# Routing moved out of the first attention, and pipelined per batch ahead of the dispatches in both expert layers

## The chip, the cores and the metric

The kernel runs on one core of one Trainium2 chip. The metric is the device time of one execution in microseconds (us), the median over runs of the same program. The kernel before was timed three times: 1424.43 us median (1423.7 to 1424.96). Smaller is better.

## The reference

A two-layer transformer forward pass over x of shape 4 batches x 512 tokens x 256, all in float32. Each of the four blocks is added to x after a layer norm of its input.

```python
x = x + attn_a(layernorm(x))      # 16 heads of 16, rotary, per-head layernorm of q and k, (q.k)**4 causal, out projection
x = x + ffn(layernorm(x))
x = x + attn_b(layernorm(x))      # 16 heads of 16, causal softmax, out projection
x = x + ffn(layernorm(x))         # the same expert weights as above

def ffn(flat):                    # 2048 tokens, 32 experts of 128 hidden units, 4 experts per token, 1 shared expert
    logits = flat @ router_w.T
    scores = sqrt(softplus(logits))
    idx = top_k(scores + expert_bias, 4)
    topv = scores[idx] / (sum(scores[idx]) + 1e-20)
    out = sum over the 4 chosen experts of topv * swiglu_e(flat)   # silu(clip(x Wg)) * clip(x Wu) @ Wd
    return out + swiglu_shared(flat)
```

## The kernel before

**Stages.** The program is a chain of blocks with a barrier of all engines between them: the first attention (`attention_a`), the first expert layer (`experts`, tag mix_a), the second attention (`attention_b`), the second expert layer (`experts`, tag mix_b), and the store. A batch is 512 tokens, held as 4 tiles of 128 tokens; x stays in SBUF (`X_sb`) throughout. There are 16 tiles in all.

**The first attention** is a list of slots written out by hand (`for slot in SLOTS`). Each engine walks the same slots in order and does what is due. Each batch has 24 units of score and weighted sum (slot u computes the scores of unit u in `score`, L788, and the weighted sum of unit u-3 in `weigh`, L803). Between the units the four tiles of the next batch are projected (L729, L738, L746, L755), and the finished tiles go through the out projection (`turn_z` L765, `project_out` L774, added to x at L970). PSUM banks 6 and 7 are each shared by several of these small jobs, so PE waits there until the last user has been read (`bank6_read`, `bank7_read`).

**Routing** is the class `Routing`. For a chunk of tiles it takes the layer norm (L193 to L226, result in `rows`), transposes each tile on PE (`turn`, L234), copies it with ScalarE (`evict`, L255, into `xr`), multiplies by the router (`logit`, L262), computes sqrt(softplus) with ScalarE functions of three different tables and some VectorE steps (`exponent`, `one_more`, `logarithm`, `softplus`, `root`), finds the top 4 experts on VectorE (`top_experts`, mask at L333), ranks the tokens of each expert with small matmuls (`ranks`, L341 to L347, copied out at L356), turns the ranks into row numbers of a table in HBM (`positions`, ends with L374) and computes the weights (`weights`, L381 to L388). Then GpSimd sends each tile's rows to the table with one indirect DMA per tile and choice (`send`, L399): 16 tiles x 4 choices = 64 dispatches per layer.

In the kernel before, 14 of the 16 tiles of the first layer are routed inside the slots of the first attention (tiles 0 to 3, 4 to 7, 8 to 11, and 12, 13), at slots listed in `turn_at`; 32 of the 64 dispatches are issued there as well. The last two tiles are routed in `experts`, which issues the other 32 dispatches. In the second layer all 16 tiles are routed inside `experts`.

**An expert layer** starts with a prologue of rounds, one batch per round: routing of a batch, the ranks, positions and weights of the batch before, transposes of the four tiles for the shared expert (`turn_tile`, L1786, copied at L1875), and the shared expert itself (`shared_up` L1797, `shared_hidden` L2011 to L2018, `shared_down` L1811, `shared_add` L2025). So in the prologue each tile is transposed twice, once for the router and once for the shared expert. A plan of 96 expert tiles is made (`make_plan`, `take_plan`). When all 64 dispatches have landed, SyncE starts to load the dispatched rows (L1637), two expert tiles (a pair) at a time. The loop over 48 pairs transposes the rows (L1657), does the up projection (L1667), clip (L1721), sigmoid (L1707), gate and hidden (L1726, L1733), transposes (L1685), the down projection (L1676), and scatters the results with indirect DMAs (L1777). At the end the four results of each token are read back and added with the weights (L2078).

**The fill.** Rows of the table that no token uses must hold finite numbers, so the table (65,536 rows of 1056 bytes, 69.2 MB) is overwritten during the first attention: 128 DMAs from a buffer `zero` of 132 numbers per partition, in pieces of 528 bytes, behind the load of the expert weights `Wgu`, on SyncE's queue.

## Time and profile before

| what | us |
|---|---|
| median of 3 runs | 1424.43 |
| profiled execution, whole time | 1426.63 |
| profiled execution, span from first to last instruction | 1424.7 |
| first attention, 0 to 405.68 | 405.7 |
| first expert layer, up to the first transpose of the loop over pairs (469.64) | 64.0 |
| second expert layer, from its first instruction (1061.78) to the same transpose (1214.90) | 153.1 |

Busy shares of the span: PE 74%, DVE (VectorE) 54%, PE weight loads 50%, ACT (ScalarE) 41%, POOL (GpSimd) 31%. The profiled execution is 1.9 us longer than its span; that is what lies around the first and the last instruction. A share is an average over stages with different limits, so each stage has to be read by itself: which engine is busy there, and what the others wait for. In the rows below a line number (L234) is a line of the kernel before; "[2.00 <-PE ps L262]" at the end of a row says that the engine sat idle for 2.00 us before it and what released it.

### The profile page before, as it was taken

Reading aid. Unit: us, or ns where it says so; the run is one execution under the profiler, and the core shown is the slowest. Engines: PE = TensorE matmul, PEld = TensorE weight load, DVE = VectorE, ACT = ScalarE, POOL = GpSimd, SP = SyncE. Lnnn points to the kernel's source line nnn. Section 1 sums busy time; section 2 is a strip of 40 time slices with the busy share of each in tenths; the row PEclk is TensorE's granted clock in tenths of the full one; section 3 lists DMA queues with packets and bytes.
Section 4 is the critical chain, followed back from the end, with each engine's and each line's share of the span. In section 5 each row is a group of like instructions: output and inputs, shape, how many; then the busy total and the mean of one; then the engine's idle time right before and its main releaser. Section 6 shows DMA issues by size and latency. Waiting matters only on the chain. (4 is left out here: it accounts for less than half of the span.)

```text
span 1424.7 us, 23502 instructions
## 1 busy us (share of the span) xinstructions
PE 1052.9 (74%) x6880; PEld 709.9 (50%) x6880; DVE 769.5 (54%) x2449; ACT 585.7 (41%) x1100; POOL 441.7 (31%) x470
## 2 busy tenths in 40 slices
PE   4798989888736899970659869698662564899960
PEld 2444445444423788860435536356331432788850
DVE  4656455737455566648572633726314565466647
ACT  2464455536631355530416436064342440355530
POOL 1212111443444256651302002020000457266650
PEclk8797776867659999995789989899785566899995
DMA  9999999999743254426000000000011122444426
GB/s 363 208 207 208 209 202 210 216 215 214 168 179 96 83 148 147 149 60 254 1 4 1 1 3 2 3 0 1 3 70 54 61 80 103 123 144 149 147 76 264
DMA packets 188214, 171.92 MB, mean 121 GB/s; under 512 B 14050, under 2 KB 174770, under 8 KB 187580
## 3 DMA queue, kind: packets, MB, share of 16 engines
q1 hardware_dynamic: 172744, 136.43, 39.1%
q0 software_dynamic: 15360, 34.13, 7.1%
q8 instruction: 55, 0.90, 0.3%
q14 instruction: 55, 0.45, 0.1%
HBM read 64.91 MB, written 113.97 MB: 126 GB/s over the span
## 5 line engine op out<-in xcount | busy, mean ns | idle before, releaser
L598 ACT ACTIVATE s_a_sb<-ps 128x1024 f32<-128x1024 f32 x96 | 84.4, 883 | 113.1 <-PE ps L788 112.9
L788 PE MATMUL ps<-qT_a_sb,kT_a_sb 32*128 32x256 f32 (+1 forms) x768 | 121.1, 444 | 8.4 <-ACT kT_a_sb L650 5.1
L1777 POOL DMA_INDIRECT results<-rows_ra_sb,toi_mix_a_sb x96 | 94.1, 980 | 96.1 <-ACT rows_ra_sb L1714 78.3
L1777 POOL DMA_INDIRECT results<-rows_rb_sb,toi_mix_b_sb x96 | 94.7, 986 | 80.1 <-ACT rows_rb_sb L1714 60.6
L1288 ACT ACTIVATE pr_b_sb<-ps 128x1024 f32<-128x1024 f32 x96 | 84.2, 882 | 63.6 <-PE ps L1408 51.6
L556 POOL TENSOR_SCALAR_AFFINE_SELECT s_a_sb<-s_a_sb 128x512 f32<-128x512 f32 x64 | 48.9, 765 | 189.6 <-ACT s_a_sb L598 189.3
L953 DVE TENSOR_TENSOR pr_a_sb<-s_a_sb 128x1024 f32<-128x1024 f32 x64 | 62.0, 968 | 80.7 <-POOL s_a_sb L556 79.9
L788 PEld LDWEIGHTS ps<-qT_a_sb,kT_a_sb 32*128 32x128 f32 x768 | 75.1, 226 | 42.4 <-issue 29.3
L1507 DVE TENSOR_REDUCE nm_b_sb<-ps 128x2 f32<-128x256 f32 (+3 forms) x128 | 94.1, 814 | 1.1 <-PE ps L1383 1.1
L1667 PE MATMUL ps<-Wgu_sb,xT_mix_b_sb 128*128 x384 | 92.6, 385 | 0.0
L1667 PE MATMUL ps<-Wgu_sb,xT_mix_a_sb 128*128 x384 | 91.8, 382 | 0.0
L399 POOL DMA_INDIRECT dispatched<-rows_rb_sb,posi_rb_sb x64 | 62.4, 976 | 84.2 <-issue 72.6
L1207 POOL TENSOR_TENSOR qk_b_sb<-qk_b_sb,stk_b_sb 128x512 f32<-128x512 f32 x16 | 18.6, 1163 | 221.5 <-ACT stk_b_sb L1259 221.5
L1405 PE MATMUL ps<-st_b_sb 99*128 99x256 bf16 (+1 forms) x384 | 69.5, 276 | 22.5 <-issue 11.4
L1381 PE MATMUL ps<-st_b_sb 96*128 96x128 bf16 (+3 forms) x256 | 62.6, 304 | 20.3 <-DVE nm_b_sb L1507 14.1
L399 POOL DMA_INDIRECT dispatched<-rows_ra_sb,posi_ra_sb x64 | 70.0, 1094 | 18.2 <-issue 16.7
L1667 PEld LDWEIGHTS ps<-Wgu_sb,xT_mix_b_sb 128*128 128x128 f32 x384 | 70.3, 193 | 7.8
L1667 PEld LDWEIGHTS ps<-Wgu_sb,xT_mix_a_sb 128*128 128x128 f32 x384 | 70.0, 192 | 7.7
L803 PE MATMUL ps<-pr_a_sb,Vs_a_sb 128*32 128x256 f32 (+1 forms) x768 | 67.7, 434 | 1.4 <-DVE z_a_sb L965 0.8
L1721 DVE TENSOR_SCALAR gu_mix_b_sb<-ps 128x512 f32<-128x512 f32 x48 | 33.2, 692 | 58.3 <-PE ps L1667 58.3
L1721 DVE TENSOR_SCALAR gu_mix_a_sb<-ps 128x512 f32<-128x512 f32 x48 | 33.2, 692 | 58.1 <-PE ps L1667 58.1
L1405 PEld LDWEIGHTS ps<-st_b_sb 99*128 99x128 bf16 x384 | 38.1, 104 | 50.5 <-issue 33.4
(371 smaller groups left out, 2411.4 us busy)
## 6 DMA issues: line engine op xcount, KB each, us to landing
dispatched<-zero_a_sb SPq DMA_DIRECT2D x128, 528.0 KB, 9.7
xs_mix_a_sb<-dispatched SPq DMA_DIRECT2D x96, 132.0 KB
xs_mix_b_sb<-dispatched SPq DMA_DIRECT2D x96, 132.0 KB
Wgu_sb<-gate_up SPq DMA_DIRECT2D x1, 8448.0 KB, 25.4
Wd_mix_a_sb<-down SPq DMA_DIRECT2D x1, 4224.0 KB, 14.5
Wd_mix_b_sb<-down SPq DMA_DIRECT2D x1, 4224.0 KB, 12.7
xT_all_mix_a_sb<-results SPq DMA_DIRECT2D x8, 512.0 KB, 6.7
rows_ra_sb<-results SPq DMA_DIRECT2D x8, 512.0 KB, 7.2
```

The lines of the kernel that those rows point to most:

```text
L399: pool.indirect_dma_start(self.xs_d, bass.IndirectOffsetOnAxis(ap=self.posi[:, t, k:k + 1], axis=0), self.rows[:, t, :], None).then_inc(se ...
L598: act.activation(s2[:, u % 3, :, 0:w], scores[u % 2][:, :, 0:w], ACT.Square).then_inc(s_read, 1)
L788: mm = pe.matmul(scores[u % 2][:, i, 0:w], kT[r:r + 32, b % 2, chunk, i % 2, mt * P:(mt + 1) * P], qT[r:r + 32, b % 2, chunk, qc * 256 + o ...
L803: mm = pe.matmul(oacc[c % 2][32 * i:32 * i + 32, off:off + w], Vs[:, b % 2, mt, 4 * g + i, :], pr[:, u % 3, i, 0:w], start=(mt == 0), stop ...
L953: v.tensor_tensor(pr[:, u % 3, :, 0:w], s, s, ALU.mult).then_inc(pD_ready, 1)
L1288: act.activation(pr[:, (u - 1) % 3, :, 0:w], src, ACT.Exp).then_inc(p_ready, 1)
L1381: pe.matmul(ps[:, bank, 0:(j + 1) * P], st[0:KS, 0, h, j * P:(j + 1) * P], st[0:KS, 1, h, 0:(j + 1) * P], start=True, stop=False)
L1405: mm = pe.matmul(scores[(u - 1) % 2][:, i, 0:w], st[0:KR, 1, h, mt * P:(mt + 1) * P], st[0:KR, 0, h, qc * 256 + off:qc * 256 + off + w], s ...
L1507: v.tensor_reduce(nm[:, j, 2 * hp:2 * hp + 2], ps[:, bank:bank + 2, 0:(j + 1) * P], AX.X, ALU.max, negate=True).then_inc(m_read, 1)
L1667: mm = pe.matmul(p_gu[p % 2][:, i, :], xT[:, p % 2, i, c, :], up[i][c], start=(c == 0), stop=(c == 1))
L1721: v.tensor_scalar(gu[:, p % 2], p_gu[p % 2], CLIP, -CLIP, ALU.min, ALU.max).then_inc(t_clip, 1)
L1777: pool.indirect_dma_start(y_d, CLS(ap=toi[:, p % RING, i:i + 1], axis=0), ys[:, p % RING, i, :], None, bounds_check=NRES - 1, oob_is_err=F ...
```

## The change

1. The first attention no longer routes. Its slots hold only attention work; the out projection of a tile comes 6 slots after the transpose of z instead of 1 slot (batches 0 to 2), z is double buffered, and q and k are buffered for four tiles rather than two.
2. `experts` routes all 16 tiles in both layers. All 64 dispatches of each layer are issued there.
3. The rounds are ordered anew. Norms of batches 0 and 1 come first, then per round b: logarithm, root and top 4 of batch b, transposes, copies, logits and exponent of batch b+1, ranks and positions of batch b, norm of batch b+2. The shared expert runs two and three rounds behind (`L_HID`, `L_ADD`).
4. Each tile is transposed once. `turn` and `evict` are gone; the logits read the copy that the shared expert uses (`xT_all`).
5. The weights (`r.weights`) are computed inside the loop over pairs, at steps 8, 14, 20 and 26.
6. Router and bias are loaded ahead of the down-projection weights `Wd`, and VectorE waits for them only after the first two norms.
7. The fill consists of 4 DMAs in pieces of 4224 bytes, read from the attention's own weights (any finite numbers will do), ahead of the load of `Wgu`.

The core of the diff:

```diff
@@ attention_a, the slots
-        out_at = [NU * b + d for b in range(NB)
-                  for d in ((20, 26, 32, 38) if b < NB - 2 else (20, 26, 30, 31) if b < NB - 1 else (14, 15, 30, 31))]
-        y_at = [NU * b + d for b in range(NB)
-                for d in ((21, 27, 33, 39) if b < NB - 2 else (21, 27, 32, 33) if b < NB - 1 else (16, 17, 32, 33))]
-        routed = [r.chunk(0, TJ), r.chunk(TJ, TJ), r.chunk(2 * TJ, TJ), r.chunk(3 * TJ, 2)]
-        turn_at = [43, 45, 47, 49, 67, 69, 71, 73, 85, 86, 88, 89, 93, 94]
...
+        out_at = [NU * b + d for b in range(NB) for d in ((20, 26, 32, 38) if b < NB - 1 else (20, 22, 30, 31))]
+        y_at = [NU * b + d for b in range(NB) for d in ((26, 32, 38, 44) if b < NB - 1 else (23, 25, 32, 33))]
@@ attention_a, SyncE
-            sp.wait_ge(zero_ready, 1)
-            blank = r.xs_d[0:E * REG, :].rearrange("(e w p n) (s c) -> w e p (n s) c", e=E, w=NB, p=P, s=2)
-            none = zero[:, :].rearrange("p (n c) -> p n c", n=1).broadcast_to((P, 2 * TJ, ROW // 2))
-            for b in range(NB):
-                for e in range(E):
-                    sp.dma_start(blank[b, e], none).then_inc(sb["filled"][b], 16)
+            sp.wait_ge(w_in, 16)
+            some = wqkv[:, :, :].rearrange("p c n -> p (c n)")[:, 0:TJ * ROW].rearrange("p (e c) -> p e c", e=1)
+            table = xs_d.rearrange("(e w p n) c -> w p e (n c)", e=E, w=NB, p=P)
+            for b in range(NB):
+                sp.dma_start(table[b], some.broadcast_to((P, E, TJ * ROW))).then_inc(sb["filled"], 16)
@@ experts, SyncE
+            r.load(sp)
             sp.dma_start(Wd[:, :, :], down_d).then_inc(wd_in, 16)
-            if 0 in left:
-                r.load(sp)
@@ experts, ScalarE
+            for b in range(2):
+                r.deviation(act, b)
+            for n in range(TJ):
+                keep_tile(act, n)
+            r.exponent(act, 0)
             for b in range(ROUNDS):
                 if b < NB:
+                    r.logarithm(act, b)
+                    r.root(act, b)
+                if b + 1 < NB:
+                    for n in range(TJ * (b + 1), TJ * (b + 2)):
+                        keep_tile(act, n)
+                    r.exponent(act, b + 1)
+                if b < NB:
+                    r.take_ranks(act, b)
+                if b + 2 < NB:
+                    r.deviation(act, b + 2)
+                if 0 <= b - L_HID < NB:
+                    act.wait_ge(clipped, b - L_HID + 1)
                     act.activation(s_sg[:, :], s_gu[:, 0, :], ACT.Sigmoid).then_inc(sig_ready, 1)
@@ experts, TensorE
+                if b + 1 < NB:
+                    for n in range(TJ * (b + 1), TJ * (b + 2)):
+                        turn_tile(pe, n)
+                    logits(pe, b + 1)
+                if b < NB:
+                    pe.wait_ge(r.lg_ready, 2 * min(b + 2, NB))
+                    r.ranks(pe, b)
+                if 0 <= b - L_HID < NB:
+                    shared_up(pe, b - L_HID)
+                if 0 <= b - L_ADD < NB:
+                    shared_down(pe, b - L_ADD)
@@ experts, VectorE
+            for b in range(2):
+                norm(b)
+            r.one_more(v, 0)
+            v.wait_ge(r.in_ready, 32)
             for b in range(ROUNDS):
+                if b < NB:
+                    r.softplus(v, b)
+                    r.top_experts(v, b)
+                if b + 1 < NB:
+                    r.one_more(v, b + 1)
+                if b < NB:
+                    r.positions(v, b)
+                if b == PLAN - 1:
+                    make_plan()
+                if b + 2 < NB:
+                    norm(b + 2)
...
+                for b in [b for b in range(NB) if WEIGH_AT[b] == p]:
+                    r.weights(v, b)
```

What stands in the engines' rows at three places. The first is PE in the first attention, near the end of batch 1 (`rows_ra` is the normed tile, `xr_ra` its transposed copy, `z_a` the attention output). Before:

```order
L803 MATMUL ps<-pr_a_sb,Vs_a_sb 32x256 x4
L812 MATMUL ps<-const_sb,oT_a_sb 128x128 x2
L765 MATMUL ps<-const_sb,z_a_sb 128x128 x2
L788 MATMUL ps<-qT_a_sb,kT_a_sb 128x256 x4
L803 MATMUL ps<-pr_a_sb,Vs_a_sb 32x256 x4
L774 MATMUL ps<-wout_a_sb,zT_a_sb 128x256 x2
L234 MATMUL ps<-const_sb,rows_ra_sb 128x128 x2
L262 MATMUL ps<-router_ra_sb,xr_ra_sb 128x32 x2
L788 MATMUL ps<-qT_a_sb,kT_a_sb 128x256 x4
```

and now, at the same place:

```order
L734 MATMUL ps<-pr_a_sb,Vs_a_sb 32x256 x4
L743 MATMUL ps<-const_sb,oT_a_sb 128x128 x2
L694 MATMUL ps<-const_sb,z_a_sb 128x128 x2
L705 MATMUL ps<-wout_a_sb,zT_a_sb 128x256 x2
L719 MATMUL ps<-qT_a_sb,kT_a_sb 128x256 x4
L734 MATMUL ps<-pr_a_sb,Vs_a_sb 32x256 x4
L719 MATMUL ps<-qT_a_sb,kT_a_sb 128x256 x4
```

The two routing rows between the units are gone, and the out projection now takes a z tile that was transposed 6 slots earlier.

The second is ScalarE at the start of the second expert layer (`rrstd` norm, `xr` and `xT_all` the copies of transposed tiles, `lg`, `ex`, `ln`, `score` the steps to the scores). Before:

```order
L275 ACTIVATE ex_rb_sb<-ex_rb_sb 128x128
L1875 ACTIVATE xT_all_mix_b_sb<-ps 128x2x128 x4
L293 ACT_TABLE_LOAD
L293 ACTIVATE ln_rb_sb<-plus_rb_sb 128x128
L309 ACT_TABLE_LOAD
L309 ACTIVATE score_rb_sb<-plus_rb_sb 128x128
L210 ACTIVATE rrstd_rb_sb<-rmv_rb_sb 128x4
L255 ACTIVATE xr_rb_sb<-ps 128x256 x4
L271 ACTIVATE lg_rb_sb<-ps 128x128
```

and now:

```order
L247 ACTIVATE ex_mix_b_sb<-ex_mix_b_sb 128x128
L265 ACT_TABLE_LOAD
L265 ACTIVATE ln_mix_b_sb<-plus_mix_b_sb 128x128
L281 ACT_TABLE_LOAD
L281 ACTIVATE score_mix_b_sb<-plus_mix_b_sb 128x128
L1684 ACTIVATE xT_all_mix_b_sb<-ps 128x2x128 x4
L243 ACTIVATE lg_mix_b_sb<-ps 128x128
```

The copies for the shared expert no longer stand between the exponent and the logarithm, and the next batch's norm no longer stands between its scores and the next copies.

The third is VectorE in the loop over pairs, at step 14 (`toi` the scatter rows, `sg` and `h` the gate and hidden values). Now:

```order
L1662 TENSOR_TENSOR toi_mix_b_sb<-tom_mix_b_sb,beyond_mix_b_sb 128x2
L354 TENSOR_TENSOR prod_mix_b_sb<-hot_mix_b_sb,score_mix_b_sb 128x128 x4
L357 TENSOR_REDUCE picked_mix_b_sb<-prod_mix_b_sb 128x16
L358 TENSOR_REDUCE total_mix_b_sb<-picked_mix_b_sb 128x4
L359 TENSOR_SCALAR total_mix_b_sb<-total_mix_b_sb 128x4
L360 RECIPROCAL total_mix_b_sb<-total_mix_b_sb 128x4
L361 TENSOR_TENSOR weight_mix_b_sb<-picked_mix_b_sb,total_mix_b_sb 128x16
L1619 TENSOR_TENSOR sg_mix_b_sb<-sg_mix_b_sb,gu_mix_b_sb 128x256
```

Before, `toi` was followed directly by `sg` at every step. The same six rows stand at steps 8, 20 and 26, in both layers.

## Rows read from the trace of the kernel before

**Rows 1.** Windows (us, busy: PE PEld DVE ACT POOL, clock, DMA, GB/s); second prologue.

```profile
1061.78:1214.90 153.12, 68.08 (x233) 43.46 (x233) 76.82 (x309) 43.17 (x81) 63.06 (x68) 0.61 0.24 87
```

**Rows 2.** Lines of PE in 0 to 406: busy us, mean ns, idle before.

```profile
L262 PE MATMUL ps<-router_ra_sb,xr_ra_sb 128*128 128x32 f32 x56 | 11.6, 341 | 8.5 <-ACT xr_ra_sb L255 7.9 <-issue 0.6
L234 PE MATMUL ps<-const_sb,rows_ra_sb 128*128 128x128 f32 x28 | 7.2, 348 | 11.7 <-ACT xT_a_sb L620 6.7 <-DVE rows_ra_sb L226 2.8 <-issue 2.2
L341 PE MATMUL ps<-mask_ra_sb,before_bf_sb 128*128 128x128 bf16 (+1 forms) x4 | 0.9, 230 | 6.9 <-DVE mask_ra_sb L333 6.5 <-issue 0.4
```

**Rows 3.** Windows of the first attention, in batches of 24 units; and of DMA.

```profile
39.00:111.60 72.60, 59.64 (x438) 32.66 (x442) 43.32 (x97) 41.57 (x74) 17.54 (x20) 0.84 1.23 207
97.50:111.60 14.10, 13.50 (x114) 7.56 (x116) 9.26 (x27) 11.40 (x21) 2.65 (x4) 1.00 1.19 204
179.20:206.75 27.55, 23.31 (x128) 12.93 (x130) 14.10 (x40) 12.89 (x24) 3.61 (x6) 0.69 1.01 210
274.80:302.40 27.60, 23.20 (x128) 12.93 (x130) 11.93 (x25) 12.67 (x23) 9.98 (x11) 0.69 0.98 212
302.40:381.30 78.90, 66.00 (x480) 38.90 (x480) 40.08 (x121) 46.35 (x76) 40.70 (x39) 0.75 1.03 224
381.30:405.68 24.38, 10.50 (x58) 6.08 (x57) 18.21 (x84) 8.58 (x17) 0.88 (x2) 0.50 0.01 4
8.00:20.00 12.00, 8.05 (x20) 4.09 (x20) 5.54 (x12) 2.05 (x5) 1.93 (x2) 1.00 1.09 408
```

**Rows 4.** Timeline of the first attention's tail: start us, us, engine line.

```profile
398.06 0.21 PE L341 MATMUL ps<-mask_ra_sb,before_bf_sb 128*128 128x64 bf16 x1 [3.38 <-DVE mask_ra_sb L333]
...
398.39 2.04 PE L774 MATMUL ps<-wout_a_sb,zT_a_sb 128*128 128x256 f32 x4
```

**Rows 5.** Timeline of the start of the second expert layer.

```profile
1075.01 1.40 DVE L193 BATCH_NORM_STATS2 rstats_rb_sb<-X_sb 128x6 f32<-128x256 f32 x4 [14.19 <-DMA bias_rb_sb<-bias]
...
1082.91 1.38 DVE L226 TENSOR_SCALAR rows_rb_sb<-X_sb,rmv_rb_sb,rrstd_rb_sb 128x256 f32<-128x256 f32 x4
...
1087.38 1.91 PE L262 MATMUL ps<-router_rb_sb,xr_rb_sb 128*128 128x32 f32 x8 [0.47 <-ACT xr_rb_sb L255]
...
1089.33 0.28 ACT L271 ACTIVATE lg_rb_sb<-ps 128x128 f32<-128x128 f32 x1 [2.00 <-PE ps L262]
...
1091.26 0.31 ACT L275 ACTIVATE ex_rb_sb<-ex_rb_sb 128x128 f32<-128x128 f32 x1
...
1095.13 1.28 ACT L309 ACT_TABLE_LOAD   x1
...
1096.43 0.31 ACT L309 ACTIVATE score_rb_sb<-plus_rb_sb 128x128 f32<-128x128 f32 x1
...
1099.53 1.02 DVE L333 TENSOR_REDUCE mask_rb_sb<-hot_rb_sb 128x128 bf16<-128x512 f32 x1
...
1115.51 0.17 DVE L374 CAST posi_rb_sb<-posf_rb_sb 128x16 int32<-128x16 f32 x1
```

**Rows 6.** Timeline of dispatches in the second expert layer, and PE's first load.

```profile
1116.51 1.05 POOL L399 DMA_INDIRECT dispatched<-rows_rb_sb,posi_rb_sb  x1 [54.02 <-issue]
...
1168.33 0.96 POOL L399 DMA_INDIRECT dispatched<-rows_rb_sb,posi_rb_sb  x1 [6.58 <-DVE posi_rb_sb L374]
...
1208.20 0.96 POOL L399 DMA_INDIRECT dispatched<-rows_rb_sb,posi_rb_sb  x1 [0.30 <-issue]
1214.90 1.12 PE L1657 MATMUL ps<-const_sb,xs_mix_b_sb 128*128 128x128 f32 x4 [11.54 <-DMA xs_mix_b_sb<-dispatched]
```

**Rows 7.** Timeline: weights in the second prologue, and one step of the loop.

```profile
1115.59 0.89 DVE L381 TENSOR_TENSOR prod_rb_sb<-hot_rb_sb,score_rb_sb 128x128 f32<-128x128 f32 x4
...
1117.86 0.21 DVE L388 TENSOR_TENSOR weight_rb_sb<-picked_rb_sb,total_rb_sb 128x16 f32<-128x16 f32 x1
...
1258.97 0.42 DVE L1733 TENSOR_TENSOR h_mix_b_sb<-sg_mix_b_sb,gu_mix_b_sb 128x256 f32<-128x256 f32 x1
...
1261.24 0.38 PE L1685 MATMUL ps<-const_sb,h_mix_b_sb 128*128 128x128 f32 x2
```

337 lines of the change are left out of this document (98 added, 239 removed).

## The prediction, as recorded before the changed kernel ran

> **What bounds the kernel now.** I began with the page's 40 slices and then read windows, stage by stage, because one share over the whole span mixes stages with different limits. In the first attention no engine is full, but PE is the one with most to do: 59.64 us of 72.60 in batch 0 [rows 3]. So I read PE's lines there, with the idle time before each: the three costliest routing lines are busy 11.6 + 7.2 + 0.9 = 19.7 us and stand idle 8.5 + 11.7 + 6.9 = 27.1 us, together 46.8 us of PE's time [rows 2]. The second expert prologue is the opposite: in 153.12 us no engine is busy for more than half, VectorE most with 76.82, and the clock granted to PE is 0.61 [rows 1]. It is a chain, so the timeline has to be followed: VectorE begins with a wait of 14.19 us for the bias [rows 5], the first dispatch is issued at 1116.51, 54.7 after the stage's start at 1061.78, the batches then follow 25.9 apart ((1168.33 - 1116.51) / 2), with GpSimd waiting 6.58 before the last batch, and PE's first load of the loop is 6.7 after the last dispatch [rows 6]. The loop is not bound by VectorE, which must only deliver the hidden values in time for PE [rows 7].
>
> **First attention.** What stands between units costs more than its own busy time, so I compare equal pieces. The last six units of batch 0, with no routing, took 14.10 us; those of batches 1 and 2, with four routed tiles, 27.55 and 27.60 [rows 3]. They also hold an out projection, which stays: 2.04 us of matmul at a low clock [rows 4], and I give it 4.4 with its transpose and waits. 27.6 - 14.1 - 4.4 = 9.1 each, 18.2 for two batches. The tail: PE waits for the mask 3.38 us just before the last out projection [rows 4], 6.5 in all [rows 2]; that projection ends at 400.4, its addition near 400.9, and the stage at 405.68 [rows 3], because the positions of the last tiles are still computed: 6.5 + 4.8 = 11.3, say 11.4. Batch 3: of PE's 46.8 us, 18.2 and 11.4 are spoken for, 17.2 is left; I take 14, as part of a removed wait returns as another (z, the masks of the scores). Sum 18.2 + 14 + 11.4 = 44. Lower bound: the tail alone, 11.4. Upper bound: batches 1 and 2 (95.2 and 95.7 long by the bounds of the windows in [rows 3]) at batch 0's 72.6 plus 8 for out projections save 29.6, batch 3 at the pace of batch 0's last units 14.5, the tail 11.4: 56.
>
> **The fill** reads and writes in longer pieces. Its 69.2 MB at the present 207 GB/s are 334 us; at the 408 GB/s of the stretch in which the weights are loaded they are 170 [rows 3]. Both end before the attention does (near 362), and the weights behind it are first used by the shared expert of `experts`, later still. I take 0. Worst case: at 207 GB/s it ends near 343, the 8.4 MB of weights another 41 us later, near 384; `shared_up` stands over 50 us behind the first norm, so even that is hidden.
>
> **The prologue of experts, now the same in both layers.** Let S be VectorE's start, 0.3 us after the barrier (the wait for the bias now stands behind two norms, and router and bias are loaded ahead of `Wd`, so it costs nothing). Two norms: from 1075.01 to 1082.91 + 1.38 is 9.3 [rows 5]. The four transposes and copies of batch 0 run beside norm 1, since norm 0 is complete earlier. Its logits: 1.91 for two tiles, 3.8 for four, of which part is beside the copies; S + 12.5. Then logits to exponent 1089.33 to 1091.57, 2.3: S + 14.8. Logarithm with its table 1.6, softplus 0.65, root with its table 1.6 (1095.13 to 1096.74), less some overlap of the load: S + 18.0. Top 4 to mask: 1096.7 to 1100.5, 3.8: S + 21.8. Then the ranks stand behind the transposes and logits of batch 1 on PE, an order that costs some 4 us; ranks copied S + 26.4, positions about 2.8, first dispatch S + 29.7. Before, it was 54.7 after the start, 40.5 without the bias wait, and there two chunks' norms, copies for the shared expert and tile-wise waits stood ahead.
>
> The dispatches then set the pace if each next batch's positions come within 20.6 us. Spacing of dispatches in a row: (1208.20 - 1168.33) / 31 = 1.286 us [rows 6]. VectorE's whole work in the old prologue, 76.82 [rows 1], less the weights that leave (1115.59 to 1118.07, 2.48 each [rows 7]) is 66.9, or 16.7 per batch; my walk along the chain of a round (two table loads, top 4, next logits, exponent, ranks, positions, norm) also gives 16.9. It is under 20.6, so GpSimd never starves: last dispatch at S + 29.7 + 63 x 1.286 = S + 110.7, first load of the loop 6.7 later, S + 117.4, or 117.7 after the barrier. The last shared expert ends about 3.5 us before that, so it hides, narrowly. First layer: 117.7 against 64.0, +53.7. Second: 117.7 against 153.1, -35.4. Together +18.3. Bounds on the first dispatch are ± 5 us, which counts twice; on the pace, 20.6 per batch below and the old 25.9 above, which gives the rival.
>
> A round changes ScalarE's table four times, two of them on its chain ahead of top 4. The load took 1.28 us (1095.13), and the function started 0.02 after its end (1096.43) [rows 5], so I count 1.3 each. The Trainium skill (ScalarE: Activation LUTs, What ACT_TABLE_LOAD costs) gives 1283 ns and a drain of about 1380 ns, 2.66 us per change of set. By its figures, an estimate, a round is 22.4 us and no longer hidden by the dispatches. The trace shows the first figure and nothing of the second.
>
> **Weights in the loop.** 2.48 us of VectorE [rows 7] at steps 8, 14, 20, 26 in both layers, ahead of gate and hidden. Hidden normally ends at 1258.97 + 0.42 = 1259.39 and PE turns it at 1261.24 [rows 7]: slack 1.85. So 2.48 - 1.85 = 0.6 us stall, times 8 = 5. Bounds: 0, where PE's slack is larger, and 8 x 2.48 = 20, where nothing hides it.
>
> **Sum.** -44 + 53.7 - 35.4 + 5 = -20.7. The profiled execution has span 1424.7 and whole time 1426.63; after, span 1404.0 and whole time 1405.9. The median of the runs before, 1424.43, is 0.3 under that span, so the runs after come to 1403.7, say 1404.
>
> **Rivals.**
> *The attention gives back all it can.* For it: batch 0 has no routing and runs at clock 0.84, the others at 0.69 in their last six units [rows 3], so fewer stalls may also raise the clock. Against it: the q, k and out work of batch 3 remains. 56 instead of 44: 1392.
> *The weights stall the loop fully*, 20 instead of 5: 1418. For it: VectorE's operations are strictly in order. Against: the slack of 1.85.
> *The attention saves only its tail, slower.* The waits of routing would be returned by those behind them: the scores' own chain from ScalarE and GpSimd to VectorE. -11.4 + 18.3 + 5 = +12: 1436. It is slower once the attention saves less than 23.3. Against: 14.10 against 27.55 for equal units.
> *The rounds are longer than the dispatches, slower.* The chain from logits to positions crosses four engines, and the old prologue with much the same steps had 25.9. Then each of three gaps costs 25.9 - 20.6 = 5.3, plus the last shared expert late, 17 per layer, 34: 1438. It is slower from a round of 24 us (20.7 / 6 = 3.4 over 20.6). For: transposes, logits and ranks share PE at a low clock. Against: the old round had 2.48 of weights, two sets of transposes and a norm on the chain.
> *A change of table costs twice its load.* With another 1.3 behind each load, where ScalarE's earlier work is not yet out, the round is 16.9 + 4 x 1.3 = 22.1, 1.5 over 20.6 in three gaps, 4.5, and three changes ahead of the first dispatch are 3.9, a shared expert later by 2: some 10.5 per layer, 21 in all, 1425. Against: the 0.02 between load and function [rows 5]. The page named above has this drain.
> *The change doesn't do what it says*: dispatches might run slower while shared matmuls and loads of `Wd` share the DMAs; 1.286 was measured beside such work, so I give it no own chance.
>
> **How the numbers follow.** The forecast (1404) 0.56, its own range 1396 to 1412; full attention gain (1392) 0.22; full stall by the weights (1418) 0.10; only the tail (1436) 0.06; long rounds (1438) 0.04; slow table changes (1425) 0.02. The range leaves out the three slowest cases and some of the low end: 1390 to 1420. A measurement of this kernel can tell about 0.2%, 2.9 us. Faster by more: 0.56 + 0.22 + most of 0.10 less what an error of ± 5 us twice takes, 0.85; within: 0.05; slower: 0.10.
>
> **What would show it.** Attention: the first expert layer begins near 362, batches 1 and 2 last about 86 each. Prologue: first dispatch 30 us after each barrier, no wait for the bias, 64 dispatches without a wait of GpSimd for positions, PE's first load 118 after the barrier in both layers. Loop: PE idle some 0.6 before the transposes of hidden at four steps. Fill: over before 360, above 207 GB/s. I am wrong if the attention ends after 383, if GpSimd waits for positions in later rounds, if the loop waits for the shared expert, or if the fill or `Wgu` is waited for.

## The result and the profile after

The changed kernel takes 1387.68 us in the median of 4 runs (1384.74 to 1389.62); the kernel before took 1424.38 beside it (1423.7 to 1424.96). The ratio is 0.974 (95% interval 0.972 to 0.976): 36.7 us faster. The forecast was 1404 with a range of 1390 to 1420. The direction was right and the size was not: the gain is 1.8 times the one forecast, and the time lies 2.3 us below the range. The profiled execution took 1387.36 with a span of 1385.7. Some executions of a kernel have a first attention some 20 us longer, with one stretch of 68 us at a granted clock of 0.50; neither of the two profiled here is one of them.

By stages, from the profiled execution of each kernel:

| stage | before | after | change | forecast |
|---|---|---|---|---|
| first attention | 405.68 | 323.68 | -82.0 | -44 |
| first expert layer, to the first transpose of its loop | 64.0 | 116.6 | +52.6 | +53.7 |
| its loop and read-back | 201.3 | 216.7 | +15.4 | +2.5 |
| second attention | 390.8 | 389.0 | -1.8 | 0 |
| second expert layer, to the loop | 153.1 | 115.9 | -37.2 | -35.4 |
| its loop and read-back | 209.8 | 223.8 | +14.0 | +2.5 |
| sum | 1424.7 | 1385.7 | -39.0 | -20.7 |

So two terms were far off and had opposite signs: the attention by 38 us, the two loops by 24 us. What stood between them came out within 2 us each.

First the windows of the changed kernel (us, busy of PE, PE's weight load, DVE, ACT and POOL, granted clock, share of the DMA engines, GB/s): the four batches and the tail of the first attention, cut at the same units as in [rows 3], and the two expert prologues, the second of which answers to [rows 1].

```profile
38.90:110.40 71.50, 58.55 (x434) 31.96 (x438) 42.01 (x92) 40.65 (x70) 17.61 (x20) 0.83 1.03 414
110.40:185.40 75.00, 66.62 (x484) 37.36 (x488) 43.86 (x102) 42.86 (x77) 16.82 (x21) 0.84 1.03 418
185.40:257.30 71.90, 63.56 (x484) 36.53 (x487) 41.80 (x85) 42.09 (x72) 16.64 (x20) 0.88 0.21 88
257.30:310.40 53.10, 48.49 (x429) 27.95 (x430) 24.26 (x47) 33.88 (x52) 13.95 (x17) 0.87 0.00 1
310.40:323.68 13.28, 8.59 (x46) 4.35 (x44) 3.90 (x10) 1.82 (x5) 0.64 (x2) 0.75 0.00 0
323.68:440.31 116.63, 56.97 (x200) 38.05 (x200) 68.50 (x273) 36.05 (x64) 63.71 (x68) 0.63 0.31 114
1046.03:1161.90 115.87, 56.79 (x201) 37.93 (x201) 68.48 (x273) 37.33 (x65) 62.99 (x68) 0.64 0.31 115
```

Batch 0 had no routing before either and is as long as it was (72.6 and 71.5). Batches 1 and 2 fell from 95.2 and 95.7 to 75.0 and 71.9, batch 3 from 78.9 to 53.1, the tail from 24.4 to 13.3 [rows 3]. The fill moves 414 GB/s against 207 and is done soon after batch 1. The granted clock of batches 1 and 2 rose from 0.71 and 0.73 to 0.84 and 0.88. Most of the time gained there is in their last six units, which took 27.55 and 27.60 at 0.69 in the kernel before [rows 3]. In the changed kernel:

```profile
171.40:185.40 14.00, 13.52 (x114) 7.61 (x116) 8.81 (x26) 11.42 (x21) 2.79 (x5) 1.00 1.06 438
243.30:257.30 14.00, 13.51 (x114) 7.60 (x117) 7.48 (x15) 11.34 (x20) 2.96 (x4) 1.00 0.01 1
```

The first 18 units of batch 1, where PE had no routing before either, took 67.6 and now 61.0, with the same 372 matmuls at 0.72 and 0.80. That difference is largely scatter between executions. Counted from the scores of the batch's first unit to those of its 19th, it is 67.1 and 60.5, but 64.6 to 66.1 in the six profiles of the experiments below that have the same first attention and the same fill, and 63.9 and 65.0 in the two that vary the kernel before.

Second, the prologues, in the timeline of the changed kernel (start us, duration us, engine, line): the first and the last dispatch of the first expert layer, PE's first transpose of its loop, then the second layer's first instruction of VectorE and its first dispatch.

```profile
352.34 1.17 POOL L370 DMA_INDIRECT dispatched<-rows_mix_a_sb,posi_mix_a_sb  x1 [27.95 <-DVE posi_mix_a_sb L347]
...
433.67 0.96 POOL L370 DMA_INDIRECT dispatched<-rows_mix_a_sb,posi_mix_a_sb  x1 [0.30 <-issue]
...
440.31 1.12 PE L1550 MATMUL ps<-const_sb,xs_mix_a_sb 128*128 128x128 f32 x4 [6.89 <-DMA xs_mix_a_sb<-dispatched]
...
1046.34 1.41 DVE L183 BATCH_NORM_STATS2 rstats_mix_b_sb<-X_sb 128x6 f32<-128x256 f32 x4 [1.26 <-POOL one_e_mix_b_sb L1750]
...
1074.61 1.05 POOL L370 DMA_INDIRECT dispatched<-rows_mix_b_sb,posi_mix_b_sb  x1 [27.87 <-DVE posi_mix_b_sb L347]
```

This answers to [rows 5, 6]. The wait of 14.19 for the bias is gone. The first dispatch comes 28.3 us after VectorE's start (in the second layer 1074.61 - 1046.34, in the first 352.34 - 323.98). GpSimd then waits for positions no more: from the first dispatch to the last it is 433.67 - 352.34 = 81.3, or 1.291 each. The positions of the first two batches of the second layer stand 16.0 apart, well under the 20.6 of a batch's dispatches:

```profile
1073.58 0.17 DVE L347 CAST posi_mix_b_sb<-posf_mix_b_sb 128x16 int32<-128x16 f32 x1
...
1089.60 0.17 DVE L347 CAST posi_mix_b_sb<-posf_mix_b_sb 128x16 int32<-128x16 f32 x1
```

 PE starts its loop 6.6 us after the last dispatch.

Third, the loop. VectorE and PE of the changed kernel around the end of step 8, where the first weights stand (timeline, an engine's rows in order of start). It answers to [rows 7].

```profile
470.59 0.38 PE L1578 MATMUL ps<-const_sb,h_mix_a_sb 128*128 128x128 f32 x2
...
470.81 0.60 PE L1550 MATMUL ps<-const_sb,xs_mix_a_sb 128*128 128x128 f32 x4
470.88 0.89 DVE L354 TENSOR_TENSOR prod_mix_a_sb<-hot_mix_a_sb,score_mix_a_sb 128x128 f32<-128x128 f32 x4
...
473.15 0.17 DVE L361 TENSOR_TENSOR weight_mix_a_sb<-picked_mix_a_sb,total_mix_a_sb 128x16 f32<-128x16 f32 x1
...
473.82 0.43 DVE L1626 TENSOR_TENSOR h_mix_a_sb<-sg_mix_a_sb,gu_mix_a_sb 128x256 f32<-128x256 f32 x1
...
474.30 0.44 PE L1578 MATMUL ps<-const_sb,h_mix_a_sb 128*128 128x128 f32 x2 [0.30 <-DVE h_mix_a_sb L1626]
...
476.29 0.63 PE L1550 MATMUL ps<-const_sb,xs_mix_a_sb 128*128 128x128 f32 x4 [1.55 <-issue]
```

The transposes of hidden (L1578) come at 474.30 where the rhythm of 3.25 would have put them at 473.84: 0.46 late, the stall that was forecast as 0.6. But the next instruction of PE (L1550), which elsewhere follows 0.22 behind, comes 1.99 behind, and its idle time is "issue": no semaphore is the cause. The step lasts 476.29 - 470.81 = 5.48. What PE's own sequencer did in that time shows when the trace is asked for the line in which PE reads from the plan which two experts the pair has (in 474.2 to 476.5):

```profile
L1536 PEldq TENSOR_LOAD <-plan_mix_a_sb x2: 308/372/437, 474.3 to 475.2; - x2
L1536 PEldq FUSED_REGOPS  x2: 151/151/151, 474.7 to 475.7; - x2
```

The reads stand behind the transposes of hidden in PE's order and ahead of L1550. In a step without a wait the sequencer is ahead of the array and they are hidden; here it was held at the wait. (That this is the cause is tested below, by reading the plan earlier.)

In six of the eight weights steps a second loss follows: the step behind it is slow as well, 4.91 to 4.96 us. The transposes and the up projection at step 16 of layer A, which begins at 498.11, and the transposes at step 17:

```profile
498.11 1.09 PE L1550 MATMUL ps<-const_sb,xs_mix_a_sb 128*128 128x128 f32 x4 [1.58 <-issue]
498.99 3.11 PE L1560 MATMUL ps<-Wgu_sb,xT_mix_a_sb 128*128 x8
...
503.02 0.60 PE L1550 MATMUL ps<-const_sb,xs_mix_a_sb 128*128 128x128 f32 x4
```

The same four transposes took 1.09 and 0.60: after the gap PE ran at the lower of its two clocks for most of the step. The granted clock is 0.66 from 498.10 to 503.00 and 1.00 from there to 506.30. Steps with weights cost 2.25 each over 3.25, and those slow ones 1.7: 4 x 2.25 + 3 x 1.7 = 14.1 in each layer, which is the whole change of the second loop and all but 1.3 of the first.

### The profile page after: what moved, and what is told of

Its sections match the earlier page's. It is cut to its first block and busy times, and to the rows that moved or that the text cites. A ratio compares the mean times of both kernels' runs of the same rounds, so it can differ in the third digit from the quotient of the medians.

```text
span 1385.7 us, 22989 instructions
## 1 busy us (share of the span) xinstructions
PE 1015.9 (73%) x6816; PEld 694.6 (50%) x6816; DVE 760.3 (55%) x2422; ACT 571.9 (41%) x1061; POOL 434.7 (31%) x469
## 5 line engine op out<-in xcount | busy, mean ns | idle before, releaser
L1670 POOL DMA_INDIRECT results<-rows_mix_b_sb,toi_mix_b_sb x96 | 94.5, 984 | 93.5 <-ACT rows_mix_b_sb L1607 74.9
L1670 POOL DMA_INDIRECT results<-rows_mix_a_sb,toi_mix_a_sb x96 | 94.0, 979 | 95.0 <-ACT rows_mix_a_sb L1607 76.3
L719 PE MATMUL ps<-qT_a_sb,kT_a_sb 32*128 32x256 f32 (+1 forms) x768 | 108.0, 405 | 9.0 <-ACT kT_a_sb L598 5.4
L1560 PE MATMUL ps<-Wgu_sb,xT_mix_a_sb 128*128 x384 | 96.8, 398 | 0.0
L1560 PE MATMUL ps<-Wgu_sb,xT_mix_b_sb 128*128 x384 | 96.1, 396 | 0.0
L719 PEld LDWEIGHTS ps<-qT_a_sb,kT_a_sb 32*128 32x128 f32 x768 | 68.1, 206 | 49.5 <-issue 36.4
L370 POOL DMA_INDIRECT dispatched<-rows_mix_a_sb,posi_mix_a_sb x64 | 63.1, 986 | 47.2 <-DVE posi_mix_a_sb L347 28.0
L1560 PEld LDWEIGHTS ps<-Wgu_sb,xT_mix_a_sb 128*128 128x128 f32 x384 | 73.2, 201 | 8.8
L1273 PE MATMUL ps<-st_b_sb 96*128 96x128 bf16 (+3 forms) x256 | 62.6, 304 | 20.3 <-DVE nm_b_sb L1399 14.1
L370 POOL DMA_INDIRECT dispatched<-rows_mix_b_sb,posi_mix_b_sb x64 | 62.4, 974 | 47.1 <-DVE posi_mix_b_sb L347 27.9
L1560 PEld LDWEIGHTS ps<-Wgu_sb,xT_mix_b_sb 128*128 128x128 f32 x384 | 72.6, 199 | 8.7
L1614 DVE TENSOR_SCALAR gu_mix_a_sb<-ps 128x512 f32<-128x512 f32 x48 | 33.2, 691 | 63.9 <-PE ps L1560 63.9
L734 PE MATMUL ps<-pr_a_sb,Vs_a_sb 128*32 128x256 f32 (+1 forms) x768 | 60.3, 390 | 2.3 <-DVE z_a_sb L880 1.8
```

Of the source, the lines that this page charges most:

```text
L370: pool.indirect_dma_start(self.xs_d, bass.IndirectOffsetOnAxis(ap=self.posi[:, t, k:k + 1], axis=0), self.rows[:, t, :], None).then_inc(se ...
L719: mm = pe.matmul(scores[u % 2][:, i, 0:w], kT[r:r + 32, b % 2, chunk, i % 2, mt * P:(mt + 1) * P], qT[r:r + 32, b % 2, chunk, qc * 256 + o ...
L734: mm = pe.matmul(oacc[c % 2][32 * i:32 * i + 32, off:off + w], Vs[:, b % 2, mt, 4 * g + i, :], pr[:, u % 3, i, 0:w], start=(mt == 0), stop ...
L1273: pe.matmul(ps[:, bank, 0:(j + 1) * P], st[0:KS, 0, h, j * P:(j + 1) * P], st[0:KS, 1, h, 0:(j + 1) * P], start=True, stop=False)
L1560: mm = pe.matmul(p_gu[p % 2][:, i, :], xT[:, p % 2, i, c, :], up[i][c], start=(c == 0), stop=(c == 1))
L1614: v.tensor_scalar(gu[:, p % 2], p_gu[p % 2], CLIP, -CLIP, ALU.min, ALU.max).then_inc(t_clip, 1)
```

## Experiments

The runs fell on several chips, on which the kernel before took 1421 to 1423 or 1462 us (there its fill ended last), so ratios are compared, and differences within one set. Where stages are given, they are from the profiled execution.

### The weights in the loop

**Weights behind the loop.** In the changed kernel:

```diff
-        WEIGH_AT = [8, 14, 20, 26]
+        WEIGH_AT = [NPAIR + L_DOWN - 1] * NB
```

> The changed kernel with the four blocks of weights moved from steps 8, 14, 20, 26 of the loop to its last step, where VectorE then waits some 14 us for the read-back of the results. In the changed kernel a weights step lasts 5.5 us against 3.25 and in six of eight cases the step behind it 4.96, which makes 14.2 in layer A and 13.9 in layer B. Theory L (the blocks cause all of that, and the wait at the end covers 4 x 2.5 = 10): both loops fall back to 209.8 and 201.3 less a little, the whole time to 1387.7 - 28 = 1360. Rival (the slow steps come from something else that changed, such as the clock after the denser prologue): the slow steps stay, 1387. Rival (the read-back's wait does not cover the block): 1360 + 2 x 10 = 1380.

Measured: 1365.34, ratio to the kernel before 0.959 (0.955 to 0.963); a second time, beside the changed kernel on one chip, 1370.37 against 1390.40, ratios 0.963 (0.960 to 0.966) and 0.980 (0.976 to 0.984). The loops take 202.5 and 209.8, to be compared with 201.3 and 209.8 in the kernel before and 216.7 and 223.8 in the changed one. From the fourth step on every step lasts 3.25 to 3.38 again. The four blocks, 10 us together, disappear in VectorE's wait for the read-back. Theory L holds, both rivals fall. This version beats both kernels.

> The changed kernel with the weights in the last step of the loop, beside the changed kernel on one chip. Theory L: 28 us less than it (14.2 in layer A, 13.9 in layer B), ratio to the kernel before near 0.956. Rival: the loop's gain is in part taken back by the read-back, 15 to 20 us.

The loops gained 11.9 and 13.1 on the control's, 25.0 in all; the medians differ by 20.0, since the first attention scatters (328.0 in the control's profile and 348.5 in this one's; more on it below).

**Weights in three pieces**, at three steps in a row (the cutting of `weights` itself is left out here):

```diff
...
-                for b in [b for b in range(NB) if WEIGH_AT[b] == p]:
-                    r.weights(v, b)
+                for b in [b for b in range(NB) if 0 <= p - WEIGH_AT[b] <= 2]:
+                    r.weights(v, b, p - WEIGH_AT[b])
```

> The changed kernel with each block of weights cut into three pieces of 0.9, 0.7 and 0.8 us, at three steps in a row. VectorE idles 1.1 us per step. Theory L (a piece under PE's slack of 1.85 for the hidden values costs nothing): the loops lose their slow steps, 1360. Rival (every microsecond of VectorE in a step moves clip, sigmoid and the copy of hidden, whatever the slack): each piece costs about itself, 8 x 2.4 = 19, so 1380.

Measured: 1374.81, ratio 0.967 (0.964 to 0.971). The loops take 207.0 and 213.9, so of 14 us in each 4 to 6 stay. It lies between the two expectations: a piece shorter than the slack costs less than itself, but not nothing.

**The plan read ahead of the wait.** PE's program in the loop of the changed kernel:

```diff
                 for q in at_step(p, 0):
-                    weights[q] = weights_of(pe, q)
+                    if q == 0:
+                        weights[0] = weights_of(pe, 0)
                     turn_x(pe, q)
...
+                if p + 1 < NPAIR:
+                    weights[p + 1] = weights_of(pe, p + 1)
                 for q in at_step(p, L_TH):
                     turn_h(pe, q)
```

> The changed kernel with PE's reads of the next pair's two expert numbers placed ahead of the transposes of hidden in each step, not behind them. Theory R (in a weights step PE's sequencer is held at the wait for hidden, and the reads, 1.9 us from 474.3 to 476.2, are then exposed): the weights steps fall from 5.5 to about 3.9 (only the stall of 0.6 is left), the slow steps behind them go too, and each loop gains 4 x 1.6 + 3 x 1.7 = 11; 1387.7 - 22 = 1366. Rival (the full 2.25 is carried by VectorE's later clip and ScalarE's later sigmoid and copies): no change, 1387.

Measured: 1369.81, ratio 0.963 (0.960 to 0.966), loops 205.7 and 214.5. A weights step of this kernel on PE, the only change being the order of the reads:

```profile
475.96 0.60 PE L1550 MATMUL ps<-const_sb,xs_mix_a_sb 128*128 128x128 f32 x4
...
479.36 0.44 PE L1578 MATMUL ps<-const_sb,h_mix_a_sb 128*128 128x128 f32 x2 [0.21 <-DVE h_mix_a_sb L1626]
479.63 0.60 PE L1550 MATMUL ps<-const_sb,xs_mix_a_sb 128*128 128x128 f32 x4
...
483.33 0.60 PE L1550 MATMUL ps<-const_sb,xs_mix_a_sb 128*128 128x128 f32 x4
```

The weights stay where they are, and the two steps now last 3.67 and 3.70 instead of 5.48 and up to 4.96; no step is slow. So theory R holds. What stays is 0.4 of stall in each of two steps, 4.4 and 4.7 us for the two loops where 2.5 was forecast; the rest of the loss was the exposed reads and the low clock that followed the longer gap. The rival falls, as VectorE's delay was left as it was.

### The fill

**The fill as before, the rest changed.** The load of `Wgu` is ahead of it again:

```diff
...
-            for b in range(NB):
-                sp.dma_start(table[b], some.broadcast_to((P, E, TJ * ROW))).then_inc(sb["filled"], 16)
+            for b in range(NB):
+                for e in range(E):
+                    sp.dma_start(blank[b, e], some.broadcast_to((P, 2 * TJ, ROW // 2))).then_inc(sb["filled"], 16)
```

> The changed kernel with the fill as before: 128 transfers in pieces of 528 bytes, behind the load of Wgu. Theory C (the first attention gained its extra 38 us from PE's clock once routing's gaps had gone, and the fill has no part): the first attention stays at 323 to 325, the time at 1387; the fill now ends near 343, 20 us after the attention, so the barrier comes at about 344: then 1408. Rival (the shorter fill gives the clock or the memory traffic free): batches 1 and 2 of the attention slow by 5 to 10 us each as well.

Measured: 1446.94, ratio 1.017 (1.014 to 1.020): with the old fill the changed kernel is slower than the kernel before. Windows of the attention's end, columns as above:

```profile
320.00:360.00 40.00, 8.92 (x48) 4.65 (x46) 4.19 (x10) 2.11 (x6) 0.63 (x1) 0.59 1.06 195
360.00:389.00 29.00, 0.00 (x0) 0.00 (x0) 0.00 (x0) 0.00 (x0) 0.00 (x0) 0.50 0.95 171
```

The attention's last addition is at 332, only 3.4 and 5.6 us behind the same one with the weights in pieces and with the plan read early, so the fill slows the compute little, as theory C had it. But the stage ends only at 389, when the fill does, 45 us later than I had written. The profile of the kernel before held this too. SyncE's waits in its first attention (total, times, longest):

```profile
SPq L416 <- PEq L416: 20.1, 1, 20.1
SPq L540 <- DMA dispatched<-zero_a_sb: 10.1, 1, 10.1
```

SyncE waited for the fill first and then 20.1 us for the other engines, so the fill ended at 405.7 - 20.1 = 385.6. I had put it at 343, by dividing 69.2 MB by 207 GB/s from about the start, though it ran behind `Wgu`. Had the fill stayed, the attention could not have ended before 385.6, and of its 82 us only 20 would have been left. The edit that I costed at nothing is what lets the rest count.

### The first attention

Where the 38 us beyond the forecast came from can be read in PE's own lines. The four forms of attention matmul with most time, before and then after (in the whole first attention; busy us, mean ns, idle before):

```profile
L788 PE MATMUL ps<-qT_a_sb,kT_a_sb 32*128 32x256 f32 (+1 forms) x768 | 121.1, 444 | 8.4 <-ACT kT_a_sb L650 5.1 <-ACT s_a_sb L598 3.3
L803 PE MATMUL ps<-pr_a_sb,Vs_a_sb 128*32 128x256 f32 (+1 forms) x768 | 67.7, 434 | 1.4 <-DVE z_a_sb L965 0.8 <-DVE pr_a_sb L953 0.4
L738 PE MATMUL ps<-wqkv_a_sb,xT_a_sb 128*128 128x512 f32 x64 | 45.4, 849 | 4.6 <-ACT kT_a_sb L650 3.7 <-DVE qk_a_sb L910 0.6 <-issue 0.4
L774 PE MATMUL ps<-wout_a_sb,zT_a_sb 128*128 128x256 f32 x64 | 29.5, 610 | 1.0 <-ACT zT_a_sb L663 1.0
```

```profile
L719 PE MATMUL ps<-qT_a_sb,kT_a_sb 32*128 32x256 f32 (+1 forms) x768 | 108.0, 405 | 9.0 <-ACT kT_a_sb L598 5.4 <-ACT s_a_sb L546 3.5
L734 PE MATMUL ps<-pr_a_sb,Vs_a_sb 128*32 128x256 f32 (+1 forms) x768 | 60.3, 390 | 2.3 <-DVE z_a_sb L880 1.8 <-DVE pr_a_sb L868 0.4
L661 PE MATMUL ps<-wqkv_a_sb,xT_a_sb 128*128 128x512 f32 x64 | 38.1, 726 | 4.6 <-ACT kT_a_sb L598 3.7 <-DVE qk_a_sb L825 0.6 <-issue 0.4
L705 PE MATMUL ps<-wout_a_sb,zT_a_sb 128*128 128x256 f32 x64 | 23.3, 501 | 1.3 <-DVE X_sb L885 1.3
```

The counts and shapes are the same; the time is 13.1 + 7.4 + 7.3 + 6.2 = 34.0 less, with the smaller forms about 37. Routing's own lines took 46.8 of PE [rows 2]; 46.8 + 37 is 84, of which 82 reached the end. So the gain is routing's time and again nearly as much in the matmuls that stayed. The granted clock of the stage went from 0.74 to 0.85. What lifted it? Four candidates were tried: the order of the out projection, GpSimd's dispatches, ScalarE's tables, and PE's own gaps. Not tried by themselves: VectorE's routing work (its busy time in the stage fell from 230.6 to 176.7 us) and the additional buffers.

**Out projection in the next slot:**

```diff
-        y_at = [NU * b + d for b in range(NB) for d in ((26, 32, 38, 44) if b < NB - 1 else (23, 25, 32, 33))]
+        y_at = [NU * b + d for b in range(NB) for d in ((21, 27, 33, 39) if b < NB - 1 else (23, 25, 32, 33))]
```

> The changed kernel with the out projection again 1 slot behind the transpose of z in batches 0 to 2, not 6. Theory C (routing's matmuls and waits lowered the clock): the first attention stays within 3 us of 323.7, 1387. Rival O (the order is what the extra gain came from): PE waits for the copy of z at 12 tiles and the attention grows by 10 to 30 us, to 1400 or more.

> The changed kernel with the out projection 1 slot behind the transpose of z, not 6, on the same chip as the changed kernel. Theory C1: a few waits for the copy of z and no more, within 5 us of it. Rival O (the order gave part of the extra gain): 8 to 25 us over it.

Measured: 1397.74 where the kernel before took 1462.40, ratio 0.953 (0.948 to 0.959), with no control on that chip; and again 1398.25 beside the changed kernel's 1391.56, ratios 0.983 (0.981 to 0.985) and 0.978 (0.974 to 0.982), whose intervals overlap. By the medians the order is worth about 7 us, between the two expectations. In the profiled executions it is more: the attention takes 338.1 against 325.4, PE's matmuls in it 284.5 against 269.1, and PE's idle time is no longer (53.6 and 56.3). So a fifth to a third of the 38 comes with the order, by the clock and not by waits of PE.

**The dispatches issued later**, in the kernel before: the three calls that send rows from the first attention are taken out, and the expert layer sends all 64.

```diff
-        unsent = range(2 if left[0] else 0, len(r.chunks))
+        unsent = range(0, len(r.chunks))
```

> The kernel before with the 32 dispatches of the first attention moved into the first expert layer, ahead of the other 32. GpSimd masks the scores, and its 38.5 us of dispatches stood between. Theory C (PE's waits for routing matter, GpSimd's dispatches do not): the attention stays within 5 us of 405.7. Rival G (the masks came late behind the dispatches and PE waited, at a lower clock): the attention falls by 15 to 30 us. The expert layer grows by some 38 us either way: 1424 + 38 = 1462 by C, 1435 to 1445 by G.

**No change of tables**, in the kernel before:

```diff
-        act.activation(self.ln[:, 0:n], self.plus[:, 0:n], ACT.Ln).then_inc(self.ln_ready, 1)
+        act.activation(self.ln[:, 0:n], self.plus[:, 0:n], ACT.Abs if self.tag == 'ra' else ACT.Ln).then_inc(self.ln_ready, 1)
```

and the same for the exponential and the root, so this kernel leaves out the three functions.

> The kernel before with the exponential, logarithm and root of the first layer's routing replaced by absolute values, so that ScalarE changes no table there (other experts are chosen, the count of rows is the same). 12 table loads of 1.28 leave ScalarE in the attention, 15.4 us. Theory C (PE's waits for copies and masks of routing matter most): the attention falls by no more than 5 us. Rival T (ScalarE, late by a table, delays scores and copies): it falls by 15 or more, 1409.

Measured: 1480.18 and 1458.07 where the kernel before took 1462.40, ratios 1.011 (1.007 to 1.014) and 0.997 (0.995 to 0.999). As times these two say little, for on their chip the fill moved 173 GB/s and ended after everything else: the stage ended at 437 and 446. What they tell is where the compute ends. The last positions, of the run with later dispatches and of the run without tables:

```profile
404.31 0.16 DVE L374 CAST posi_ra_sb<-posf_ra_sb 128x8 int32<-128x8 f32 x1
```

```profile
401.28 0.16 DVE L374 CAST posi_ra_sb<-posf_ra_sb 128x8 int32<-128x8 f32 x1
```

In the kernel before the last positions were at 402.6. Neither 38.5 us of GpSimd nor 15.4 of ScalarE's table loads moved the end by more than 2, on another chip, so that as much could hide in the chips' difference but not 15. Rivals G and T, which wanted 15 or more, fall.

**Routing's matmuls, and then their copies.** In the changed kernel, at the old slots (`EXTRA` is the old `turn_at`), on constant data. The first run has only the matmuls. The second also has ScalarE copy the transposes and the matmuls wait for the copy:

```diff
+                for at in [at for at in EXTRA if at == slot]:
+                    wait(pe, xT_ready, issued["xT"])
+                    wait(pe, v_ready, issued["v"])
+                    wait(pe, zT_ready, issued["zT"])
+                    for c in range(2):
+                        pe.transpose(p_xT[:, c * P:(c + 1) * P], wout[:, c, 0:P], ident)
+                for at in [at for at in EXTRA if at + 2 == slot]:
...
+                    for c in range(2):
+                        pe.matmul(p_v[:, 0:E], wout[:, c, 0:P], wout[:, c, P:P + E], start=(c == 0), stop=(c == 1))
```

> The changed kernel with routing's matmuls put back into the first attention at the same 14 slots, reading constant data and read by nobody: 28 transposes and 56 matmuls of 32 columns, no norm, no copy, no wait for one (results unused). Theory C1 (the gaps, not the work, lower the clock): it costs their busy time at the full clock, 6 to 12 us, 1397, and the last six units of batches 1 and 2 stay at clock 1.00. Rival C2 (more matmul work itself makes the throttle grant less): batches 1 and 2 fall to 0.69 to 0.75 again and the attention grows by 25 or more, 1413.

> The changed kernel itself, as the measure for the three that share its chip: each theory expects about 0.974 of the kernel before, or less where the old fill (which ended 385.6 us after the start in the profile of before, and later on a chip with slower transfers) sets the end of the first attention.

> The changed kernel with routing's 28 transposes and 56 matmuls back in the first attention at their old slots, on constant data, nothing reads or waits for them. Theory C1 (gaps lower PE's clock, work does not): 6 to 12 us over the changed kernel on the same chip. Rival C2 (the work itself): 25 or more over it. The run before this gave a first attention of 341 us against 337 for the kernel with the out projection in the next slot on that chip, which speaks for C1.

> As the run before it, and each pair of transposes is now copied by ScalarE and the matmuls read the copy, with the waits that go with it (14 copies of 0.38 us; no norm, no exponent, no masks and no ranks). Theory C1 (the waits open gaps, and these lower the clock in the last six units of batches 1 and 2): the last six units of batches 1 and 2 take 20 or more instead of 14.0 and the attention is longer by 15 to 30 us than without the waits. Rival W (the waits for copies alone do not do it, the chain of masks and ranks is needed): within 8 us of the run before it.

Measured on one chip: changed kernel 1391.56, matmuls alone 1405.76, with copies 1424.21; ratios to the kernel before 0.978 (0.974 to 0.982), 0.986 (0.981 to 0.990) and 1.001 (0.998 to 1.003). The matmuls alone cost 14 (on another chip, without control, 1409.74 at 0.964), the waits for 14 copies another 18. Theory C1 expected 6 to 12 and 15 to 30, rival C2 25 or more for the matmuls, and rival W at most 8 for the copies; W falls. With a part of routing back, no norm, no exponent, no ranks and no dispatch, the changed kernel has lost its whole lead, 33 us. In the profiled executions the attention is 370.5 with copies against 325.4, and the scores, which nothing touched, take 114.1 against 107.7 us. Without the added forms (10.5 + 6.2) PE is busy 285.7 us with copies and 269.1 in its control, 16.6 more. The last six units of batches 1 and 2 take 28.0 and 25.9 again, against 14.5 in the control. But they are not at 1.00 with the matmuls alone either: in the three profiles of that kernel those of batch 1 took 20.1 once (clock 0.92) and 26.6 twice (0.68), with 2.9 us of PE idle each time, and those of batch 2 20.1. So equal idle time comes with a different clock from one execution to the next.

**Gaps and no matmul.** The question with nothing else added to PE: 14 waits of PE, each for a copy that ScalarE makes behind the scores of the slot.

```diff
+                for i in [i for i in range(len(EXTRA)) if EXTRA[i] == slot]:
+                    act.activation(copied[:, i % 2, :], wout[:, 0, :], ACT.Copy).then_inc(e_ready, 1)
...
+                for i in [i for i in range(len(EXTRA)) if EXTRA[i] == slot]:
+                    pe.wait_ge(e_ready, i + 1)
```

> The changed kernel, as the measure for the three others on its chip: about 0.975 of the kernel before.

> The changed kernel with 14 waits of PE at the slots where routing's transposes stood, each for a copy of 256 columns that ScalarE makes behind the scores of the same slot. No matmul is added. Theory G (gaps alone lower the clock): the gaps are some 1.5 us each, 14 x 1.5 = 21, and the same matmuls take 10 to 20 us more than the 270 they take in the changed kernel, so 30 to 40 us in all. Rival N (gaps cost only themselves, or less where they fall into waits that were there): 10 to 21 us, and scores stay at 108 us busy.

> The changed kernel with routing's matmuls on constant data, unread. As measured before, 14 us over the changed kernel. Theory G: of that 14.5 is their busy time, and 10 us are waits for the shared bank; the matmuls that stay take 5 to 10 us more. Rival N: they take as long as in the changed kernel.

Measured on one chip: changed kernel 1390.40, gaps alone 1444.47, matmuls alone 1403.94; ratios 0.980 (0.976 to 0.984), 1.018 (1.015 to 1.020) and 0.987 (0.983 to 0.991). PE's lines with the gaps, in the first attention:

```profile
L724 PE MATMUL ps<-qT_a_sb,kT_a_sb 32*128 32x256 f32 (+1 forms) x768 | 128.4, 466 | 33.4 <-ACT copied_a_sb L636 24.7 <-ACT kT_a_sb L601 5.5 <-ACT s_a_sb L549 3.3
L739 PE MATMUL ps<-pr_a_sb,Vs_a_sb 128*32 128x256 f32 (+1 forms) x768 | 69.7, 444 | 0.4 <-DVE pr_a_sb L875 0.4
```

and the same lines of its control:

```profile
L719 PE MATMUL ps<-qT_a_sb,kT_a_sb 32*128 32x256 f32 (+1 forms) x768 | 108.6, 406 | 8.6 <-ACT kT_a_sb L598 5.0 <-ACT s_a_sb L546 3.5
L734 PE MATMUL ps<-pr_a_sb,Vs_a_sb 128*32 128x256 f32 (+1 forms) x768 | 61.2, 395 | 2.3 <-DVE z_a_sb L880 1.8 <-DVE pr_a_sb L868 0.4
```

The gaps are 24.7 us in all, seen as 12 waits of 0.7 to 3.7. The attention grew from 328.0 to 384.2, by 56, and all of PE's matmuls in it from 271.0 to 308.9, by 38. Two places make up most of that, and they have to be told apart. The first is the last six units of batches 1 and 2, where three of the waits each stand. From the first scores of one unit to those of another, the control and then the kernel with gaps:

```profile
174.65:189.10 14.45, 13.96 (x122) 7.85 (x118) 7.74 (x23) 12.63 (x22) 2.27 (x4) 1.00 1.06 445
245.97:260.44 14.47, 13.98 (x123) 7.86 (x119) 6.69 (x14) 12.55 (x21) 2.98 (x4) 1.00 0.01 1
```

```profile
169.88:196.71 26.83, 21.24 (x123) 11.22 (x119) 10.52 (x30) 14.41 (x26) 3.85 (x5) 0.68 1.04 435
259.26:285.53 26.27, 20.23 (x123) 10.94 (x119) 7.56 (x15) 14.21 (x25) 2.83 (x5) 0.74 0.00 1
```

PE is idle 5.6 and 6.0 us instead of 0.5, and the same matmuls take 7.3 and 6.3 us more, at 0.68 and 0.74 of the clock instead of 1.00. In the kernel before these units take 28.0 and 28.1 by the same cut, and here no matmul is added. So gaps alone lower the clock of what stands around them, as theory G has it, and here cost somewhat more than their own length again. Rival N falls.

The second place is the last batch to the end of the stage: the control, the kernel with gaps, and the kernel with the weights behind the loop, whose first attention is the control's and has no added gap:

```profile
260.44:328.00 67.56, 58.29 (x486) 33.06 (x482) 28.93 (x58) 36.15 (x58) 15.52 (x18) 0.85 0.00 1
```

```profile
285.53:384.20 98.67, 83.91 (x482) 44.41 (x482) 28.98 (x56) 39.28 (x63) 12.58 (x18) 0.60 0.00 1
```

```profile
260.50:348.50 88.00, 80.82 (x486) 43.49 (x482) 29.46 (x58) 37.35 (x58) 12.64 (x19) 0.61 0.00 1
```

The last two have a stretch of 68 us at 0.50 here (293.6 to 361.8 and 263.8 to 331.9), the control has not, though PE was busy 58.29 of its 67.56 us. So 20.4 of the 31.1 us that the gaps' kernel lost in this batch also came without a gap. For the same reason the means of the whole stage prove little: scores of 466 ns and sums of 444 look like the 444 and 434 of the kernel before, but the kernel with the weights behind the loop has 449 and 433. Without that stretch the gaps' price would be some 36 us (an estimate, 56.2 - 20.4), of which the gaps themselves are at most 24.7 and the clock makes up the rest; that is within the 30 to 40 of theory G. Whether gaps also bring such a stretch on is open: all four executions with gaps took 1440.6 to 1448.2, four of the control 1384.6 to 1396.0, and only the profiled ones show their clock.

What is not settled, then, is how the clock is granted from one execution to the next. Up to the start of the last batch, at 260.4 and 260.5, the control and the kernel with the weights behind the loop agree within 0.1 us; the stage then took 328.0 and 348.5. Executions of one set lie 5 to 25 us apart, and medians of the same kernel differ by up to 6 us between sets, so the 20 us of the weights were read from the loops.

So of the 37 us, the clock that the routing's matmuls and copies take (16.6 in a profile) and the order of the out projection (15.4) would make up 32 if they add, which was not tried; the share of each is uncertain by as much as executions differ.

## Why the prediction was wrong, point by point

- **First attention: the term that failed.** The step was "27.6 - 14.1 - 4.4 = 9.1 each", and with it "of PE's 46.8 us, 18.2 and 11.4 are spoken for, 17.2 is left". I treated the ledger of PE's busy and idle time as all there was to give back, and put the matmuls that stay at nothing. They gave 37 us: PE's busy time in the stage fell by 56.9 (323.1 to 266.2), of which 19.7 was routing's own. Gaps hold down the clock of what stands around them, as the last six units with gaps alone showed; the order of the out projection has a part in it too. The 4.4 was also misread: batch 0's last six units, the 14.10, hold an out projection as well,

```profile
103.97 1.13 PE L774 MATMUL ps<-wout_a_sb,zT_a_sb 128*128 128x256 f32 x4
```

so nothing was to be taken off for it, 8.8 us in two batches; these units went to 14.0 and not 18.5. Batch 3 gave 25.8 where I took 14. Batch 2's first 18 units, where I had expected nothing, went from 68.1 to 57.9 (18 of 390 matmuls there had been routing's). The clock was in [rows 3] for every stretch, 0.69 beside 1.00, and I used it only in a rival (1392 at 0.22), and there only up to batch 0's own pace, which batch 3 then beat. The tail was right: 13.3 where 24.4 less 11.4 gives 13.
- **The loops: mechanism right, size wrong.** "2.48 - 1.85 = 0.6 us stall, times 8 = 5". The stall was 0.46. What the sum had at nothing was PE's queue behind the waiting instruction: the reads of the plan (1.5 in each of eight steps) and the clock after the gap (1.7 in six of the eight steps behind). The runs with the plan read early and with the weights behind the loop show both. Measured 29.4 in all, also over the upper bound of 20, which assumed that a delay cannot cost more than itself.
- **The prologues: right.** First dispatch 28.3 after VectorE's start (29.7 forecast), spacing 1.291 (1.286), the loop 116.6 and 115.9 after the barrier (117.7). GpSimd waits for no later positions, so the rival of longer rounds falls. A round took 16.0 (16.9 forecast). The rival of the table's drain falls with it: behind the exponential, which ends at 1060.23, the load of the logarithm's table and the logarithm itself follow without a pause:

```profile
1060.25 1.28 ACT L265 ACT_TABLE_LOAD   x1
1061.54 0.31 ACT L265 ACTIVATE ln_mix_b_sb<-plus_mix_b_sb 128x128 f32<-128x128 f32 x1
```

The Trainium skill (ScalarE: Activation LUTs, What ACT_TABLE_LOAD costs) has 1380 ns of drain at each such change. This trace does not agree: 0.02 us ahead of the load and 0.01 behind it.
- **The fill: right for the changed kernel.** It cost nothing, for it ran at 414 GB/s where I took 408. The worst case, a fill at 207 GB/s that ends near 343, was called hidden because the attention was to last until 362; it ended at 324, so at that rate the fill would have shown. In its old place, behind `Wgu`, it ended at 385.6.
- The two errors partly cancelled, -38 and +24, and that the time came out only 2.3 us below the range is luck. The version with the weights behind the loop takes the second away: 1365 and 1370.

## What to carry to other kernels

When work with waits leaves a stage that PE carries, do not price it at its busy and idle time alone: compare the durations of the same matmuls in stretches with and without it, and let the ones that stay run at the better clock in one case of the sum. Look at several executions before a difference in the clock is given a cause. When work is put into a tight loop, ask what the stalled engine's sequencer does behind the wait (register loads above all), and put such work into a wait that exists anyway; here the one at the loop's end took 10 us at no cost. And compute when a background transfer ends by its place in its queue, since a change that shortens the stage may uncover it.

## What the runs showed of the hardware

- Waits of PE of 5.6 and 6.0 us in two stretches of 14.5 us lengthened them to 26.8 and 26.3: the same matmuls took 21.2 and 20.2 us instead of 14.0, at 0.68 and 0.74 of the clock instead of 1.00.
- The reads of two expert numbers from the plan by PE's sequencer kept the array idle for 1.55 us when they stood behind a wait; with the reads ahead of the wait the step fell from 5.48 to 3.67.
- Table loads of ScalarE took 1.28 us each, with 0.02 us before and 0.01 behind them in the chain from exponential to logarithm.
- The fill as 4 DMAs in pieces of 4224 bytes ran at 414 GB/s and as 128 DMAs in pieces of 528 bytes at 207, and on other chips at 195 and 173: the first differed little between chips (413 to 414), the second by a sixth. The number of DMAs and the length of the pieces were not varied apart.
- One stage, the same program: 328.0 and 348.5 us, the last batch of it 67.6 and 88.0 at 0.85 and 0.61 of the clock, with 68 us at 0.50 in the longer one while PE was busy.
